# Turning the features of two graph layers by transposing DMAs instead of TensorE

**Trace summary.** The page is one execution under the profiler, slowest core; times in us unless marked ns, Lnnn a source line. Parts: engine busy times, 40 slices in busy tenths (PEclk is TensorE's granted clock), DMA queues, the critical chain, the costliest instruction groups (busy, mean ns, idle before and its releaser), DMA issues.

```text
span 1275.8 us, 32826 instructions
## 1 busy us (share of the span) xinstructions
PE 1185.3 (93%) x9920; PEld 690.4 (54%) x9920; DVE 1109.3 (87%) x3756; ACT 803.1 (63%) x1567; POOL 933.5 (73%) x1749
## 2 busy tenths in 40 slices
PE   3555999999999999999999999999999999999974
PEld 1223555555555555555555555555555555565541
DVE  6454999999999999999999999999999999999973
ACT  2454766666666666766666667666666666666653
POOL 2244778777877788778877878787878787888763
PEclk9677999999999999999999999999999999999996
DMA  9000000000000000000000000000000000000000
GB/s 344 1 8 8 15 29 28 26 17 27 27 27 13 27 27 27 13 27 27 27 13 27 27 27 13 27 27 27 14 26 27 27 17 23 27 27 28 8 14 19
DMA packets 29563, 37.84 MB, mean 30 GB/s; under 512 B 11505, under 2 KB 28017, under 8 KB 29265
## 3 DMA queue, kind: packets, MB, share of 16 engines
q1 hardware_dynamic: 29520, 37.34, 9.1%
HBM read 24.74 MB, written 12.58 MB: 29 GB/s over the span
## 4 chain that ended last, share of the span: by engine, by line
POOL 46%; issue 19%; PE 15%; DVE 15%; ACT 3%; DVEq 1%; POOLq 1%; DMA 1%; SPq 0%; ACTq 0%
POOL co L410 7%; POOL cg L407 7%; PE bank L748 7%; POOL yg L431 5%; POOL x L420 4%; POOL sm L383 4%; POOL sc L369 3%; POOL sm L369 3%; POOL hrow L415 3%; DVE cx L1011 3%; POOL hrow L379 3%; POOL s L369 2%; PE bank L768 2%; POOL sy L369 1%; POOL keep L383 1%
## 5 line engine op out<-in xcount | busy, mean ns | idle before, releaser
L748 PE MATMUL bank<-wg,hT 128*128 128x384 f16 x3456 | 622.7, 329 | 0.0
L748 PEld LDWEIGHTS bank<-wg,hT 128*128 128x128 f16 x3456 | 319.1, 98 | 221.2 <-issue 40.9
L431 POOL TENSOR_TENSOR yg<-y,gout 128x512 f32<-128x512 f32 x128 | 162.4, 1269 | 7.7 <-DVE y L1083 7.7
L554 ACT ACTIVATE small<-small,sm 128x64 f32<-128x64 f32 x128 | 36.7, 287 | 186.0 <-DVE sm L954 186.0
L768 PE MATMUL bank<-hv,attT 128*128 128x384 f16 x768 | 149.2, 332 | 1.8 <-DVE attT L1003 1.8
L996 DVE TENSOR_TENSOR hv<-bank,hv 128x384 f16<-128x384 f32 x256 | 141.4, 552 | 4.4 <-ACT hv L561 0.2
L410 POOL TENSOR_TENSOR co<-cg,lnb 128x384 f32<-128x384 f32 x128 | 129.5, 1012 | 10.1
L415 POOL TENSOR_TENSOR hrow<-co,hrow 128x384 f16<-128x384 f32 x64 | 58.4, 913 | 101.5 <-ACT co L577 101.5
L407 POOL TENSOR_TENSOR cg<-cn,lnw 128x384 f32<-128x384 f32 x128 | 127.5, 996 | 6.4 <-DVE cn L1027 4.3
L561 ACT ACTIVATE hv<-bank 128x384 f16<-128x384 f32 x256 | 122.9, 480 | 0.1
L615 ACT ACTIVATE yr<-yg,sy 128x1024 f32<-128x1024 f32 x64 | 73.6, 1150 | 70.4 <-DVE sy L1109 70.4
(11 more groups left out here) (120 smaller groups left out, 2437.1 us busy)
## 6 DMA issues: line engine op xcount, KB each, us to landing
xr<-x SPq DMA_DIRECT2D x64, 192.0 KB, 2.3
out<-res SPq DMA_DIRECT2D x64, 192.0 KB, 2.0
stage_gcn<-w_gcn SPq DMA_DIRECT2D x6, 576.0 KB, 7.6
stage_in<-w_in SPq DMA_DIRECT2D x1, 3072.0 KB, 16.3
adjr<-adj SPq DMA_DIRECT2D x64, 32.0 KB, 2.0
stage_gcn<-w_out SPq DMA_DIRECT2D x1, 1536.0 KB, 8.1
gout<-g_out SPq DMA_DIRECT2D x1, 512.0 KB, 10.4
lnw<-ln_w SPq DMA_DIRECT2D x1, 384.0 KB, 9.8
```

The costliest lines, as they stand in the source:

```text
L431: pool.tensor_tensor(yg[:, cols], y[:, cols], gout[:, cols], ALU.mult).then_inc(yg_done, 1)
L748: last = pe.matmul(bank[kind][:, 0:D], hT[layer][:, a, c, :], wg[:, layer, b, kind, c, :], start=False, stop=(n == 3 * KC - 1))
```

**Old kernel.**

| what | before |
|---|---|
| median of three runs | 1279.39 us (1278.43 to 1280.48) |
| the profiled execution's own time | 1277.63 us |
| its span | 1275.8 us |
| mean granted TensorE clock | 0.971 |
| busy: TensorE matmul, VectorE, GpSimd, ScalarE | 93%, 87%, 73%, 63% |
| DMA queue of SyncE, share of 16 DMA engines | 9.1% |

**Computes.**

```python
def layer(h, params):                       # twice, in float32
    u = einsum('bid,bjd->bij', h, h) / sqrt(384)
    a = softmax(u); delta = a * adj
    attn = delta / (delta.sum(-1) + 1e-10)
    hl, hs, hr = h @ wl.T + b_l, h @ ws.T + b_s, h @ wr.T + b_r
    ctx = (attn * upper) @ hl + diag(attn)[..., None] * hs + (attn * lower) @ hr
    return relu((ctx - mean) / sqrt(var + 1e-12) * g + beta)
x = x + layer(layer(layernorm(x)))
x = x + bitlinear(silu(gate) * up)          # gate, up = bitlinear(layernorm(x)), rows quantized
```

**Modification.** The six transposes and the copy are left out in both layers. One transposing DMA for each layer and tile, issued by SyncE, reads `hrow` and writes `hT`. Who waited for the transposes or for the copy now waits for its semaphore `hT_in`. SyncE's step starts with the turn of layer 1 of tile t-1, then comes the load, then the turn of layer 0 of tile t+1, then the store; its loop is written out for all tiles.

```diff
+            def turn_h(layer, t):
+                sp.wait_ge(n0_lo if layer == 0 else h2_lo, t.count())
+                if t.back(1).exists():
+                    sp.wait_ge(valued[layer], t.back(1).count(3))
+                sp.dma_start_transpose(hT[layer][:, :, :, :].rearrange("p a c i -> p (a c) i"),
+                                       hrow[layer][:, :, :].rearrange("p a n -> p (a n)")).then_inc(hT_in[layer], 16)
+
             def step(t):
                 new, old = t.back(-2), t.back(4)
+                if t.back(1).exists():
+                    turn_h(1, t.back(1))
                 if new.exists() and new.back(RING).exists():
                     sp.wait_ge(bias_zero, 1)
                     sp.wait_ge(x2_done, new.back(RING).count())
                     load(new)
+                if t.back(-1).exists():
+                    turn_h(0, t.back(-1))
                 if old.exists():
...
-            steps(sp, step)
+            for s in range(-1, tiles + 4):
+                step(Tile(0, s, tiles))
...
             def first_lo(t):
...
-                    pool.wait_ge(turned[0], t.back(1).count())
+                    pool.wait_ge(hT_in[0], t.back(1).count(16))
...
             def first_hi(t):
...
-                    act.wait_ge(turned[0], t.back(1).count())
+                    act.wait_ge(hT_in[0], t.back(1).count(16))
...
-            def evacuate_hT(layer, t):
-                act.wait_ge(turned[layer], t.count())
-                if t.back(1).exists():
-                    act.wait_ge(valued[layer], t.back(1).count(3))
-                act.activation(hT[layer][:, :, :, :], hT_ps, ACT.Copy).then_inc(hT_done[layer], 1)
...
             def second_hi(t):
...
-                    act.wait_ge(turned[1], t.back(1).count())
+                    act.wait_ge(hT_in[1], t.back(1).count(16))
...
-                on(b, evacuate_hT, 1)
...
-                on(n, evacuate_hT, 0)
...
-            def transpose_h(layer, t):
...
-                for part in range(2):
-                    for c in range(KC):
-                        last = pe.transpose(hT_ps[:, part, c, :],
-                                            hrow[layer][:, part, c * P:(c + 1) * P], ident[:, :])
-                last.then_inc(turned[layer], 1)
-
             def scores(layer, t):
-                pe.wait_ge(hT_done[layer], t.count())
+                pe.wait_ge(hT_in[layer], t.count(16))
...
             def transpose_y(t):
                 pe.wait_ge(yq_done, t.count())
-                wait_first(pe, (hT_done[0], t.back(-4), 1, 1), (hT_done[1], t.back(-2), 1, 1),
-                           (yT_done, t.back(1), 1, 1))
+                wait_first(pe, (yT_done, t.back(1), 1, 1))
...
-                on(b, transpose_h, 1)
...
-                on(n, transpose_h, 0)
```

More of the change, by code:

```diff
@@ L159, in build @@
         up_ps = ctx.enter_context(nc.psum_tensor("up_ps", [P, HALF], f32))
-        hT_ps = turn[:, 0:D].bitcast(f16).rearrange("p (a c i) -> p a c i", a=2, c=KC)
         yT_ps = turn[:, :].bitcast(f16).rearrange("p (c i) -> p c i", c=HC)
@@ L201, in build @@
             "stat", "var", "rstd", "z", "hi", "lo"))
-        turned = per_layer("turned")
-        hT_done = per_layer("hT_done")
+        hT_in = per_layer("hT_in")
         scored = per_layer("scored")
```

**Outcome.** The kernel needs nearly the same time, 0.39% more.

The changed kernel takes 1285.22 us (1283.02 to 1287.02), the kernel before 1279.93 us in the same measurement: a ratio of 1.0039, 95% interval 1.0028 to 1.0051. It is slower by 0.4%; the forecast was faster by about 2%.

The account below looks back on a forecast made before the run. TensorE, busy throughout an 18.05 us tile, was taken to set the pace until VectorE's order takes over. Removing 0.66 us a tile gives 42 us, about 30 counted as earned: likeliest 1250 us, between 1237 and 1500.

Parts of the forecast that it names:

- TensorE's 0.66 us a tile: Mid-run tiles: two groups of six transposes removed from TensorE, 42 us in 64 tiles, a floor near 1237 us.
- about 30 of 42 us: Whole run: the part of TensorE's removed time counted as earned, since VectorE would have only 1.0 us idle a tile.
- The bound by VectorE's busy time: Mid-run tile: VectorE keeps its 16.4 us of work, leaving 1.0 us idle in a 17.4 us tile.
- The transfers fit: Two 192 KB turns a tile: 4 to 6 us each estimated, against 6.3 us free for layer 1, about 8 for layer 0.
- The strongest way to the other side: Turns of 8 us or more make TensorE wait before both layers' scores, net loss over 2 us a tile, 1420 us.
- The other side: Whole kernel: slower by over 0.2% than the kernel before, chance 0.47.
- the copies taken off ScalarE: Each tile: ScalarE loses two copies of 0.81 us, which no one waits for now.

**Why the prediction was wrong.**

**The main cause.** The time grew because the first tile's features are turned late. In the kernel before TensorE did it at 8.75 us; in the changed kernel the transfer is issued at 25.10 us, behind a weight load that waits for its staging space, and the first scores start at 32.66 instead of 10.45 us. The first result comes 8.2 us later (151.31 against 143.11), and the whole span is 6.3 us longer, since all further tiles together earn only 2.05 us. With the first tile's layer 0 alone turned by TensorE again, and the other 127 turns left to the DMA, the kernel took 1274.26 us, 11 us less than the changed kernel and 0.44% less than the kernel before. The prediction looked at one tile in the middle and put the start at nothing, although the change put the first turn behind a queue with a wait in it.

**The step that failed.** The prediction took TensorE's 0.66 us a tile off the path and counted about 30 of 42 us as earned, because TensorE was busy throughout and waited for nothing, so that each instruction taken off it would shorten the tile. This is the larger miss: of the 35 us between the forecast of 1250 us and the measured time, about 28 are this gain that did not come, and about 8 are the start. TensorE was not alone at the limit. With the transposes and copies left out of the kernel before, and no transfer in their place, the time fell only to 1273.38 us, 0.54%. In the changed kernel a tile in the middle takes 18.11 instead of 18.14 us (mean of four), and TensorE waits about half a microsecond in each for ScalarE's rounded features. The bound by VectorE's busy time (16.4 us of a tile) was too loose; it left out what VectorE, GpSimd and ScalarE wait for each other.

The chain that ended last (followed back from the last instruction, at each step to what released it) showed this before the change. On the whole page before it was 46% GpSimd and 15% TensorE; in the loop of four tiles, between 200 and 1060 us, it holds no TensorE work at all (63% GpSimd, 20% issue, 15% VectorE). There it goes round through the same wait as after the change (start, us, what; "issue" is time for which the view names no work):

```profile
734.67 1.56 issue
...
736.27 0.91 POOL hrow L415
```

TensorE was busy in 798.57 of the 800 us between 300 and 1100 us, so the two limits lay so close that its list of waits was empty. They come apart in the last tiles, whose steps are written out behind the loop. First the kernel before, then the changed kernel:

```profile
1146.53 0.34 PE turn L702 x6
1146.87 0.65 PE bank L748 x4
...
1158.27 0.34 PE turn L702 x6
```

```profile
1140.29 1.57 issue
...
1141.90 0.91 POOL hrow L425
...
1148.19 1.23 POOL yg L441
...
1151.40 0.14 DVE sm L939
...
1158.38 1.57 issue
```

Before, these last tiles are nothing but TensorE, 18.05 us each. After, the chain leaves TensorE and goes round through GpSimd and VectorE, 17.97 us each: the next limit stood 0.08 us behind the first. The 1.57 us of "issue" are GpSimd's wait for a ReLU that ScalarE does behind a rounding of 1.15 us, which itself waits 1.2 us for VectorE's row maximum. With these two ScalarE steps swapped in the changed kernel, this wait fell from 1.6 to 0.3 us, and the time from 1285.2 to 1276.9 us. But 0.55 us less of GpSimd's work off this chain earned nothing (1287.7 us). A row maximum shorter by 0.53 us took the last tiles from 17.97 to 17.66 us, but the loop lost it again and the kernel took 1289.1 us. So the pace behind TensorE is set by the order in which these three engines wait for each other, not by the sum of work of one of them. What would give the full 0.66 us a tile was not found.

**What held.** The transfers fit, as forecast, and more easily: they land in 2.8 us where 4 to 6 were estimated and 6.3 were free. The strongest way to the other side, transfers of 8 us and 1420 us in all, did not happen. The other side came by a way that the prediction did not have, and that the measured time lies inside 1237 to 1500 us is luck: all that was said for the part above the kernel before was slow transfers. That the copies taken off ScalarE are worth nothing was not tested alone; GpSimd's wait for ScalarE's ReLU was 1.60 us with them and 1.61 us without.

**Not shown.** In the loop a tile takes 0.09 us more than in the written-out steps before the change, and 0.14 after it; which engine's turn of the loop costs it, no run isolates. That the loop of the kernel before is held by GpSimd and VectorE is read from its chain; the swap of the two ScalarE steps was run in the changed kernel alone. A first turn issued by SyncE ahead of the weight load was not run. That the slower VectorE normalization ate what the shorter maximum had earned is read from durations and from the chain, not from a run of its own.

**What to carry to other kernels.**

An engine that never waits is a limit, but not proof that it is the only one: before its saving is counted, see whether the chain that ended last goes through it, and leave the work out entirely and see what the kernel takes, which here gave 7 us of 42. When work moves to a queue that is served in order, look at its first use: what stands ahead of it in the queue, and what those entries wait for. Where several engines' order sets the pace, look for the step that another engine waits for and try to move it up: here that earned 8 us, while shortening a single instruction earned nothing, in two tries.

**What the runs showed of the hardware.**

A transposing transfer of 192 KB from SBUF to SBUF lands in 2.8 us, a plain load of that size in 2.3; the transpose occupies SyncE's issue for 1.22 us instead of 0.33. Packets rose from 29,563 to 131,962, about 800 of some 246 bytes for each turn, and the queue's share of the DMA engines from 9.1% to 20.1%, with no wait of TensorE for it in the middle of the run. The Trainium skill, "Advanced Engine Details and Errata", section "X-Bar Transpose (TRN2)", says that such transfers are as fast as regular ones; by the landing times here this nearly holds (2.8 against 2.3 us), for the issue it does not.

VectorE's normalization of 128x384 float32 elements took 0.47 to 0.58 us in the middle of the changed kernel, but 1.24 us where it began together with a GpSimd product of the same size, and an edit that shortened other work moved it there. In the kernel with that edit one of the two waits for the other: where the product starts 0.02 to 0.05 us behind it, the normalization ends 0.21 to 0.23 us after the product (750.42 against 750.21 us); where the product starts 0.09 to 0.15 us behind it, the normalization takes 0.47 us and the product 1.18 to 1.24 instead of 1.00. The Trainium skill, "GPSIMD Engine Reference", section "Key points", says that GpSimd shares its SBUF interfaces with VectorE, with contention for some VectorE instructions; the longer durations agree with that.
